# Two quantised feed-forwards with overlapped batches, and a last projection with stores and scatters on separate queues

### What is the reference?

```python
def fp4_quant_dequant(x):
    xb = x.reshape(shape[:-1] + (shape[-1] // BLOCK, BLOCK))
    scale = jnp.maximum(jnp.max(jnp.abs(xb), axis=-1, keepdims=True) / 6.0, 1e-12)
    xn = xb / scale
    idx = jnp.searchsorted(_MID, jnp.abs(xn))
    return (_GRID[idx] * jnp.sign(xn) * scale).reshape(shape)
def fp4_linear(x, w):
    return jnp.einsum('bsk,nk->bsn', fp4_quant_dequant(x), fp4_quant_dequant(w))
# layers 0 and 1, feed-forward (128 -> 352 -> 128)
h = jax.nn.silu(fp4_linear(x, w_gate)) * fp4_linear(x, w_up)
return fp4_linear(h, w_down)
...
# layer 3: attention with q = k = v, and a routed feed-forward with 8 experts
q = jnp.einsum('bse,oe->bso', x, wq) + bq
...
buf = jnp.zeros((E * C + 1, H)).at[slot].add(x_flat * keep[:, None])
```

### What does the change do?

In the feed-forwards all loops are written out, and each engine gets a fixed order in which work of neighbouring batches alternates: VectorE rounds the next x between the second and third multiply and adds y of the batch before after it has rounded h; TensorE turns and projects h of the batch before after gate and up of this one. HH, t and the scales of h get two buffers, and the rounding of x gets buffers of its own. The arithmetic is the same. In the last projection SyncE issues all twelve stores of a batch, and GpSimd issues only the 64 scatters, without waiting for any split. The other projections keep their two queues. The buffer declarations are left out of the diff.

```diff
@@ -792,28 +792,30 @@
                 b = i // NJ
                 sp.wait_ge(split, i + 1)
                 for dst, table in jobs[i % NJ][3]:
-                    for row, p in table[0::2]:
-                        sp.dma_start(dst[b, row:row + HD, :].rearrange("d (h f) -> h d f", h=H), PARTS[:, i % 4, p, :]).then_inc(stored[i % 4], 16)
+                    for n, (row, p) in enumerate(table):
+                        if n % 2 == 0 or spread is not None:
+                            sp.dma_start(dst[b, row:row + HD, :].rearrange("d (h f) -> h d f", h=H), PARTS[:, i % 4, p, :]
+                                         ).then_inc(stored[i % 4] if n % 2 == 0 else stored_too[i % 4], 16)
             for k in range(4):
                 sp.wait_ge(stored[k], ring_stored(N - 4 + k))
                 sp.wait_ge(stored_too[k], ring_stored(N - 4 + k))
 
         @block.gpsimd
         def _(pool):
+            if spread is not None:
+                rows, slots, to = spread
+                for t in range(NT):
+                    for k in range(2):
+                        pool.indirect_dma_start(to[:, :], bass.IndirectOffsetOnAxis(slots[:, k, t:t + 1], 0), rows[:, t, :], None
+                                                ).then_inc(scattered, 16)
+                pool.wait_ge(scattered, 16 * 2 * NT)
+                return
             for i in range(N):
                 b = i // NJ
                 pool.wait_ge(split, i + 1)
                 for dst, table in jobs[i % NJ][3]:
                     for row, p in table[1::2]:
                         pool.dma_start(dst[b, row:row + HD, :].rearrange("d (h f) -> h d f", h=H), PARTS[:, i % 4, p, :]).then_inc(stored_too[i % 4], 16)
-                if spread is not None:
-                    rows, slots, to = spread
-                    for t in range(i * NT // N, (i + 1) * NT // N):
-                        for k in range(2):
-                            pool.indirect_dma_start(to[:, :], bass.IndirectOffsetOnAxis(slots[:, k, t:t + 1], 0), rows[:, t, :], None
-                                                    ).then_inc(scattered, 16)
-            if spread is not None:
-                pool.wait_ge(scattered, 16 * 2 * NT)
 
 
 NQ = 4 * B
...
@@ -1339,72 +1343,122 @@
         @block.vector
         def _(dve):
             def round_x(b):
-                fp4(dve, XN[:, ds(4 * b, TB), :].rearrange("p a f -> p (a f)"), XQ[:], sc[:, 0:NBX], inv[:, 0:NBX],
-                    t[:, 0:S], m[:, 0:S]).then_inc(xq_ready, 1)
+                if b >= 1:
+                    dve.wait_ge(xt_ready, b)
+                fp4(dve, XN[:, TB * b:TB * b + TB, :].rearrange("p a f -> p (a f)"), XQ[:], scx[:], invx[:], tx[:], mx[:]).then_inc(xq_ready, 1)
                 dve.drain()
 
-            dve.sem_inc(y_added, 1)
+            def multiply(b, j):
+                dve.wait_ge(silu_ready, TB * b + j + 1)
+                dve.tensor_tensor(HH[:, b % 2, j * FF:(j + 1) * FF], G[:, j % 2, :], u_ps[:, j % 2, 0:FF], ALU.mult).then_inc(h_made, 1)
+
+            def add(b):
+                dve.wait_ge(y_ready, b + 1)
+                xs = X[:, TB * b:TB * b + TB, :].rearrange("p a f -> p (a f)")
+                dve.tensor_tensor(xs, y_ps[:], xs, ALU.add).then_inc(y_added, 1)
+
             round_x(0)
-            def batch(b, more):
-                for j in range(TB):
-                    dve.wait_ge(silu_ready, TB * b + j + 1)
-                    dve.tensor_tensor(HH[:, j * FF:(j + 1) * FF], G[:, j % 2, :], u_ps[:, j % 2, 0:FF], ALU.mult).then_inc(h_made, 1)
+            for b in range(B):
+                multiply(b, 0)
+                multiply(b, 1)
+                if b + 1 < B:
+                    round_x(b + 1)
+                multiply(b, 2)
+                multiply(b, 3)
                 dve.drain()
-                fp4(dve, HH[:], HH[:], sc[:], inv[:], t[:], m[:]).then_inc(hq_ready, 1)
+                fp4(dve, HH[:, b % 2, :], HH[:, b % 2, :], sc[:, b % 2, :], inv[:], t[:, b % 2, :], m[:]).then_inc(hq_ready, 1)
                 dve.drain()
-                dve.wait_ge(xt_ready, b + 1)
-                if more:
-                    round_x(b + 1)
-                dve.wait_ge(y_ready, b + 1)
-                xs = X[:, ds(4 * b, TB), :].rearrange("p a f -> p (a f)")
-                dve.tensor_tensor(xs, y_ps[:], xs, ALU.add).then_inc(y_added, 1)
-                dve.drain()
-
-            with dve.Fori(0, B - 1) as b:
-                batch(b, True)
-            batch(B - 1, False)
+                if b >= 1:
+                    add(b - 1)
+            add(B - 1)
 
         @block.tensor
         def _(pe):
-            with pe.Fori(0, B) as b:
+            def turn_x(b):
                 pe.wait_ge(xq_ready, b + 1)
+                if b >= 1:
+                    pe.wait_ge(xqt_ready, b)
                 for j in range(TB):
                     last = pe.transpose(xt_ps[:, j * P:(j + 1) * P], XQ[:, j * P:(j + 1) * P], ident[:])
                 last.then_inc(xt_ready, 1)
-                pe.wait_ge(xqt_ready, b + 1)
-                for j in range(TB):
-                    if j >= 2:
-                        pe.wait_ge(h_made, TB * b + j - 1)
-                    pe.matmul(g_ps[:, j % 2, 0:FF], XQT[:, j * P:(j + 1) * P], WGU[:, 0:FF], start=True, stop=True)
-                    pe.matmul(u_ps[:, j % 2, 0:FF], XQT[:, j * P:(j + 1) * P], WGU[:, FF:2 * FF], start=True, stop=True).then_inc(gu_ready, 1)
+
+            def gate_up(b, j):
+                if j == 0:
+                    pe.wait_ge(xqt_ready, b + 1)
+                if TB * b + j >= 2:
+                    pe.wait_ge(h_made, TB * b + j - 1)
+                pe.matmul(g_ps[:, j % 2, 0:FF], XQT[:, j * P:(j + 1) * P], WGU[:, 0:FF], start=True, stop=True)
+                pe.matmul(u_ps[:, j % 2, 0:FF], XQT[:, j * P:(j + 1) * P], WGU[:, FF:2 * FF], start=True, stop=True).then_inc(gu_ready, 1)
+
+            def turn_h(b):
                 pe.wait_ge(hq_ready, b + 1)
                 for c, (c0, n) in enumerate(CH):
-                    if c == 2:
-                        pe.wait_ge(hqt_ready, 3 * b + 1)
+                    if 3 * b + c >= 2:
+                        pe.wait_ge(hqt_ready, 3 * b + c - 1)
                     for j in range(TB):
-                        last = pe.transpose(ht_ps[0:n, c % 2, j * P:(j + 1) * P], HH[:, j * FF + c0:j * FF + c0 + n], ident[:])
+                        last = pe.transpose(ht_ps[0:n, (3 * b + c) % 2, j * P:(j + 1) * P], HH[:, b % 2, j * FF + c0:j * FF + c0 + n], ident[:])
                     last.then_inc(ht_ready, 1)
+
+            def down(b):
                 pe.wait_ge(hqt_ready, 3 * b + 3)
-                pe.wait_ge(y_added, 1 + b)
+                if b >= 1:
+                    pe.wait_ge(y_added, b)
                 for j in range(TB):
                     for c, (c0, n) in enumerate(CH):
                         last = pe.matmul(y_ps[:, j * P:(j + 1) * P], HQT[0:n, c, j * P:(j + 1) * P], WD[0:n, c, :],
                                          start=(c == 0), stop=(c == 2))
                 last.then_inc(y_ready, 1)
 
+            turn_x(0)
+            gate_up(0, 0)
+            gate_up(0, 1)
+            for b in range(B):
+                gate_up(b, 2)
+                gate_up(b, 3)
+                if b >= 1:
+                    turn_h(b - 1)
+                if b + 1 < B:
+                    turn_x(b + 1)
+                if b >= 1:
+                    down(b - 1)
+                if b + 1 < B:
+                    gate_up(b + 1, 0)
+                    gate_up(b + 1, 1)
+            turn_h(B - 1)
+            down(B - 1)
+
         @block.scalar
         def _(act):
-            with act.Fori(0, B) as b:
+            def copy_x(b):
                 act.wait_ge(xt_ready, b + 1)
                 act.activation(XQT[:], xt_ps[:], ACT.Copy).then_inc(xqt_ready, 1)
-                for j in range(TB):
-                    act.wait_ge(gu_ready, TB * b + j + 1)
-                    if j >= 2:
-                        act.wait_ge(h_made, TB * b + j - 1)
-                    act.activation(G[:, j % 2, :], g_ps[:, j % 2, 0:FF], ACT.Silu).then_inc(silu_ready, 1)
+
+            def silu(b, j):
+                act.wait_ge(gu_ready, TB * b + j + 1)
+                if TB * b + j >= 2:
+                    act.wait_ge(h_made, TB * b + j - 1)
+                act.activation(G[:, j % 2, :], g_ps[:, j % 2, 0:FF], ACT.Silu).then_inc(silu_ready, 1)
+
+            def copy_h(b):
                 for c, (c0, n) in enumerate(CH):
                     act.wait_ge(ht_ready, 3 * b + c + 1)
-                    act.activation(HQT[0:n, c, :], ht_ps[0:n, c % 2, :], ACT.Copy).then_inc(hqt_ready, 1)
+                    if c == 0 and b >= 1:
+                        act.wait_ge(y_ready, b)
+                    act.activation(HQT[0:n, c, :], ht_ps[0:n, (3 * b + c) % 2, :], ACT.Copy).then_inc(hqt_ready, 1)
+
+            copy_x(0)
+            silu(0, 0)
+            silu(0, 1)
+            for b in range(B):
```

(17 more changed lines are left out.)

### Where does the old version spend its time?

The page is one execution under the profiler, slowest core; times in us unless marked ns, Lnnn a source line. Parts: engine busy times, 40 slices in busy tenths (PEclk is TensorE's granted clock), DMA queues, the critical chain, the costliest instruction groups (busy, mean ns, idle before and its releaser), DMA issues. The chain is left out here.

```text
span 4443.5 us, 68068 instructions
## 1 busy us (share of the span) xinstructions
PE 2959.2 (67%) x21547; PEld 1611.6 (36%) x21547; DVE 2377.8 (54%) x4808; ACT 1767.3 (40%) x4259; POOL 809.7 (18%) x1093
## 2 busy tenths in 40 slices
PE   5588734285443678777887577877777630768885
PEld 2344323154332344444444333333333320752221
DVE  4566466454674566666664344445544441137775
ACT  2355412121111455545554244444444300227675
POOL 2100000021001444444442300000000007022220
PEclk9789866587665899999998666666666655879998
DMA  3422110000001000000000477777777514663331
GB/s 112 76 53 50 40 43 0 8 1 6 0 0 43 19 15 18 18 18 17 10 18 9 140 189 188 189 194 194 189 190 197 135 41 142 169 133 53 58 56 38
DMA packets 457690, 340.63 MB, mean 77 GB/s; under 512 B 64351, under 2 KB 418842, under 8 KB 457378
## 3 DMA queue, kind: packets, MB, share of 16 engines
q1 hardware_dynamic: 434562, 302.49, 27.9%
q0 software_dynamic: 11008, 27.28, 2.1%
q10 hardware_dynamic: 11808, 7.08, 0.6%
HBM read 174.71 MB, written 146.81 MB: 72 GB/s over the span
## 5 line engine op out<-in xcount | busy, mean ns | idle before, releaser
L1156 DVE TENSOR_REDUCE a_soft_NM<-a_soft_s_ps 128x2 f32<-128x1024 f32 (+3 forms) x512 | 515.2, 1021 | 235.3 <-PE a_soft_s_ps L1091 133.3
L1190 ACT ACTIVATE a_soft_PTS<-a_soft_st_ps 128x512 f32<-128x512 f32 (+3 forms) x1024 | 458.9, 523 | 173.5 <-PE a_soft_st_ps L1067 101.9
L465 PE MATMUL a_soft_pt_ps<-net_ident,a_soft_PR 128*128 128x128 f32 x1280 | 328.2, 369 | 116.1 <-ACT a_soft_PTS L567 110.4
L613 ACT ACTIVATE a_soft_PR<-a_soft_s_ps,a_soft_least 128x128 f32<-128x128 f32 (+3 forms) x512 | 263.6, 526 | 341.3 <-DVE a_soft_least L588 227.1
L1062 PE MATMUL a_soft_st_ps<-a_soft_QS,a_soft_KS 50*128 50x512 bf16 (+4 forms) x1024 | 263.0, 365 | 72.8 <-ACT a_soft_PTS L1190 40.7
L465 PEld LDWEIGHTS a_soft_pt_ps<-net_ident,a_soft_PR 128*128 128x128 f32 x1280 | 182.7, 180 | 214.7 <-ACT a_soft_PR L613 154.6
L1104 PE MATMUL a_soft_o_ps<-a_soft_PTS,a_soft_VR 128*32 128x512 f32 (+3 forms) x2048 | 249.5, 562 | 0.1
L2212 PE MATMUL f_run_ps<-f_run_WQKV,f_run_HT 128*128 128x512 f32 x384 | 229.5, 689 | 15.5 <-DVE f_run_RS L1433 8.3
L2545 ACT ACTIVATE f_run_PB<-f_run_ps,f_run_MX 128x128 f32<-128x128 f32 x512 | 179.8, 377 | 136.6 <-DVE f_run_MX L2427 136.6
L2350 POOL TENSOR_TENSOR f_run_QK<-f_run_QK,f_run_T 128x512 f32<-128x512 f32 x128 | 163.2, 1275 | 366.4 <-DVE f_run_T L2405 363.9
L569 DVE COPY a_soft_PTS<-a_soft_pt_ps 128x512 f32<-128x512 f32 (+3 forms) x320 | 169.4, 529 | 69.3 <-PE a_soft_pt_ps L465 42.2
(11 more groups left out here) (376 smaller groups left out, 6473.5 us busy)
## 6 DMA issues: line engine op xcount, KB each, us to landing
a_soft_BIAS<-skew_d SPq DMA_DIRECT2D x256, 191.0 KB, 4.2
band_d<-a_soft_PR SPq DMA_DIRECT2D x256, 191.0 KB, 3.7
skew_d<-a_soft_RS SPq DMA_DIRECT2D x128, 256.0 KB, 4.4
a_soft_PB<-band_d SPq DMA_DIRECT2D x128, 256.0 KB, 3.1
f_run_W<-in_L_ffn_w SPq DMA_DIRECT2D x72, 256.0 KB, 2.7
a_soft_QS<-query_rows_d SPq DMA_DIRECT2D x32, 384.0 KB
query_rows_d<-a_proj_PARTS SPq DMA_DIRECT2D x72, 128.0 KB
query_rows_d<-a_proj_PARTS POOLq DMA_DIRECT2D x72, 128.0 KB
```

Of the source, the lines that this page charges most:

```text
L465: last = pe.transpose(pt_ps[:, slot, kb * P:(kb + 1) * P], PR[:, n % NPR, OFF + kb * P:OFF + (kb + 1) * P], ident[:])
L613: act.activation(PR[:, n % NPR, OFF:OFF + width(j)], s_ps[:, n % 4, 0:width(j)], ACT.Exp, bias=least[:, n:n + 1], scale=-1.0).then_inc(pro ...
L1156: dve.tensor_reduce(NM[:, T % 2, j, p, :], s_ps[:, ring["s", a] % 2, :, 0:width(j)], AX.X, ALU.max, negate=True).then_inc(max_ready, 1)
L1190: act.activation(PTS[:, T % 2, 2 * p + par, kb, q0:S], st_ps[:, e % 3, q0:S], ACT.Exp, scale=scale).then_inc(probs_ready, 1)
```

### How long did it take before?

| | before |
|---|---|
| time, median of 3 (lowest to highest) | 4421.69 us (4418.83 to 4434.67) |
| profiled execution: its own time, and its span | 4445.3 us, 4443.5 us |
| mean granted TensorE clock | 0.769 |
| TensorE busy | 2959.2 us, 67% of the span |
| VectorE busy | 2377.8 us, 54% |
| ScalarE busy | 1767.3 us, 40% |
| GpSimd busy | 809.7 us, 18% |
| first feed-forward, stretch shown below | 226.0 us from 586.5 |
| second feed-forward, stretch of the same extent | 224.6 us from 1124.0 |

### What did the forecast say?

The prediction took VectorE, idling in serial batches, to bound the two quantised feed-forwards and GpSimd's issues the last projection. It summed 4421.7 - 96 - 32 = 4294 us, range 4272 to 4328.

### Did it help?

The edit saved 3.4% of the run time.

The changed kernel takes 4271.13 us (median; 4264.54 to 4281.60) against 4422.69 us: a ratio of 0.9657, 95% interval 0.9638 to 0.9676, so 151.6 us less.

What follows compares the result with a forecast made beforehand.

Steps and rivals of the forecast that it cites:

- VectorE bounds the feed-forwards, and the other engines have room: First quantised feed-forward: VectorE busy 146.9 of 226.0 us, TensorE 107.6, ScalarE 54.4; no other engine would bind under overlap.
- The waits go because of overlap: Feed-forwards: while VectorE rounds h, nearly 12 us, TensorE and ScalarE finish the next gate and previous down projection.
- 64 us of waits less 14 for first fill and last drain, 50 for each feed-forward, 96 for both after an allowance: Feed-forwards: waits of 39.1 and 25.1 us shrink to about 14; about 100 us for both, taken as 96.
- the allowance: Feed-forwards: 96 us taken instead of about 100, since extra semaphore gaps may cost a little.
- The projection: 64 scatters in 81 us, last one 32 us earlier, the same 12.4 us behind it: Last projection: without stores GpSimd issues scatters 1.27 us apart from about 3674, the last at about 3755 instead of 3787.0.
- One queue can carry the stores: Last projection: one queue moves 12.6 MB of stores; even at 150 GB/s they would end near the scatters.
- the sum: time before less the two terms: Whole kernel: 4421.7 less 96 for the feed-forwards and 32 for the last projection gives 4294 us.
- the range that was given: Whole kernel: 4272 to 4328 us around the forecast of 4294 us.
- The strongest way to the other side: Fixed feed-forward orders interlock, no overlap; 96 stores on one queue at half rate end 40 us later: 4460 us; slower 0.02.

Runs made afterwards that it cites:

- the two measurements: The whole change against the kernel before, measured twice without further edit: 4271.13 us (ratio 0.9657), then 4279.87 us (0.9668).
- the second: The whole change measured once more, no edit to the kernel after, against the kernel before: 4279.87 us, ratio 0.9668.
- the seven traces: Profiles of the kernel before (twice), loops written out, projection alone, feed-forwards alone, and the whole change (twice).

### Why was the prediction right in its mechanism and short in its sum?

The main cause of the measured outcome is that VectorE hardly waits any longer in the two quantised feed-forwards: its waits for the gate and for the down projection fell from 64.2 to 20.7 us in the first of them, a batch takes 20.45 instead of 27.77 us, and the two stages together lost 47 + 51 = 98 us in the traces. With that part changed alone the kernel took 4323.4 us, 104 us less. The second cause is GpSimd's chain in the last projection, 36 us in the traces; changed alone it took 34 us off. Together that is 134 us by the traces. The intervals of the two measurements allow 143 to 160 and 139 to 155 us, so something is left over. About 10 us of it lie in the projection of the relative attention, unchanged code that took 40.4 to 41.6 us in the three traces with the changed feed-forwards and 50.8 to 53.3 us in the four with the old ones.

- **VectorE bounds the feed-forwards, and the other engines have room.** Right. In the 175.7 us of the changed stage VectorE is busy 143.1 us, TensorE 104.3, ScalarE 33.6, and between the first batch and the last VectorE waits for no other engine.
- **The waits go because of overlap.** Right, and tested: with the loops only written out and the serial order and the old buffers kept, the waits stayed at 40.6 and 26.1 us and the time at 4425.8 us.
- **64 us of waits less 14 for first fill and last drain, 50 for each feed-forward, 96 for both after an allowance.** The size was right, the terms were not. 20.7 us of waits stayed in the first feed-forward, not 14. The fill was 5.10 + 1.83 and the drain 7.69, near the forecast, but the last batch was forgotten: it has no next x to round between its second and third multiply, so VectorE waits there 2.87 + 1.82 us. Against that stood 3.5 us that the forecast did not count: the multiplies that need not wait take 0.95 us for two instead of 1.04 (16.7 to 15.4 us for all), and 2.2 us of idle time went that had lain, 0.29 us in each serial batch, between the rounding of h and that of the next x. 43.5 + 3.5 = 47 us; the second feed-forward gave 51. That 96 came so near to 98 is in part luck: the forgotten wait, the uncounted gains and the allowance nearly cancel.
- **The projection: 64 scatters in 81 us, last one 32 us earlier, the same 12.4 us behind it.** The chain was right to the microsecond: measured from the slots, the last scatter starts 82.4 instead of 114.5 us later, 32.1 us. What was mis-sized is the tail, taken as unchanged; it is 8.5 us now (8.4 with the projection changed alone, 12.4 with it unchanged). So the term is 36, not 32. Why the tail is shorter was not tried.
- **One queue can carry the stores.** Right: 246 GB/s at a DMA share of 0.85 with stores on one queue and scatters on the other, against 263 GB/s at 0.90 in the first 20 us of the shared arrangement. The last store was issued 12 us before the last scatter. The Trainium skill, "DMA: Bandwidth & Descriptors", section "Issuing engines are not separate DMA queues", says that transfers run on the same 16 engines whichever engine starts them and that a second issuer only saves issue time; this trace agrees, with 246 GB/s from the one queue and the scatters.
- **The step that failed is the sum: time before less the two terms, and nothing for the rest of the kernel.** The terms came to 128 us where the changed stages lost 134: the shorter tail in the projection is 4 us of that, the feed-forwards 2. The rest of the kernel stood at nothing without a reason. But the projection of the relative attention, which the change does not touch and in which TensorE is busy nearly all the time, was about 10 us shorter in every trace with the changed feed-forwards, at a granted clock of 0.90 to 0.98 instead of 0.66 to 0.71. 134 + 10 = 144 us would give 4278 us, inside the range that was given. What lies beyond that is of the size of the scatter: executions of the unchanged kernel ran from 4404.9 to 4437.2 us, and the profiled one took 4445.3 us; the start of the first attention differed by 12 us and the relative attention by 21 us between profiles of kernels in which both are the same code; and the one profile that the forecast rested on had 30 us in its last attention (clock 0.95 instead of 1.00) that did not come back. The first measurement, 4271.1 us, lies 0.9 us below the range and the second, 4279.9 us, inside it. A lower bound only 22 us under the forecast left no room for terms 6 us short, an untouched stage 10 us faster and stages that move by 10 to 20 us.
- **What stays open.** Why the clock in that untouched projection was higher is not known, and that the change is the reason is likely by the seven traces but not shown. In all seven traces it starts there at 0.50, after some 30 us in which TensorE did little; it then rose further in the three kernels with the changed feed-forwards. The two halves alone took 104 and 34 us, 138 together, the whole 149 to 152. An effect that only the two together have is neither shown nor excluded, since each figure is uncertain by about 9 us.

The strongest way to the other side, an interlock of the fixed orders and a store queue at half the rate, did not happen: VectorE waited for no engine between the first batch and the last, and no store was issued behind the last scatter.

### What carries over to other kernels?

Where one engine rounds, multiplies and adds in a serial batch, add up its idle time by releaser. That sum, less the first fill, the last drain and the batch at the end that has no successor to fill it, is what to expect from a fixed interleaved order; here it gave 43.5 of the 47 us, while writing out the loops without changing the order gave nothing. A queue of indirect transfers with a fixed pitch is a chain: without the 42 stores that its engine had issued between the first and the last of 64 scatters, these two lay 23.6 us closer together. So move other transfers to an engine whose queue has bandwidth left. Before a difference of two profiles is explained, profile the unchanged kernel twice and compare stage by stage: here one untouched stage differed by 30 us from one execution to the next. Then look in the untouched stages for what goes with the change in every trace, as 10 us did here, and give the range of a forecast room for both.

### What did the runs show of the hardware?

- An indirect scatter of 128 rows cost GpSimd 0.96 us in the median and a gap of 0.30 us behind it, in a stretch where the DMA engines were 85% busy as well as after the stores had ended, where they were 15% busy. Its bar is not the transfer: from issue to landing the median was 3.3 us. The Trainium skill, "Perfetto Trace Analysis", section "DMA Instruction — SWDGE (GPSIMD)", says that the profiler ends such a bar when the descriptors are written, not when the data has moved; the 0.96 against 3.3 us agree.
- Loads of ScalarE's tables, 15 of 1.28 us in the loops of the first feed-forward, fell to one both when the loops were only written out and when the order was changed. With the loops only written out the time did not move (4425.8 us), so these 18 us lay off the path.
- The granted clock of TensorE in the last attention, a long, untouched stage, was 0.95 in one execution and 1.00 in the others, and the stage took 455.8 instead of about 426 us. What made it fall in that one execution is not known.
- In an untouched projection in which TensorE was busy nearly all the time, the granted clock was 0.66 to 0.71 with the old feed-forwards (50.8 to 53.3 us) and 0.90 to 0.98 with the changed ones (40.4 to 41.6 us), in seven of seven traces. The changed code had run more than a millisecond before. What connects the two is not known.
